# One scan of 1024 columns per state, and other steps for the projection and output units of a group

## The chip, the cores and the metric

The kernel runs on one core of one Trainium2 chip. The metric is the device time of one execution in microseconds (us), lower is better. Engines are named as in the profile: PE (TensorE matmul) and PEld (its weight load), DVE (VectorE), ACT (ScalarE), POOL (GpSimd), SP (SyncE, which issues the DMAs).

## The reference

A tower block on 8 sequences of 256 tokens with 256 features, all in fp32: a state space kernel makes the tokens, one class token is put ahead of each sequence, a Mamba layer runs over the tokens, and a mixture of 8 experts (top 2) closes the block. The change is in the Mamba layer alone:

```python
xz = x @ in_proj_w.T;  x_inner, z = split(xz, 2)
xc = silu(conv4(x_inner) + conv_b)                 # 512 channels
x_dbl = xc @ x_proj_w.T                            # 1 + 16 + 16 columns: dt, B, C
dt = softplus(x_dbl[..., :1] @ dt_proj_w.T + dt_proj_b)
dA = exp(dt * A);  dBx = dt * B * xc               # per channel and state, 16 states
h = dA_t * h + dBx_t;  y_t = sum_n h * C_t         # scan over the tokens
y = (y + D * xc) * silu(z);  out = layernorm(y @ out_proj_w.T + x)
```

The class token is the first of its sequence and the same for all 8, so the state behind it (`h0`, channels by states) is computed once, ahead of the layer, and every sequence starts its scan from it.

## The kernel before

The program has three stages: the state space kernel and the class token (to about 105 us), the Mamba layer (to about 763 us), and the experts. The Mamba stage works through 8 groups, one per sequence. A group has 256 tokens (`GT`) and 512 channels in 4 blocks of 128 partitions (`KD`), and it is scanned in 16 steps, one per state n.

In the step of state n the five engines do this, each in its own program (functions `scan` of each engine):

- POOL makes `bx` two steps ahead: `dtxt` (dt times xc, tokens on the partitions) times B of this state (L708), two instructions, one for each half (c) of 128 tokens. It also adds part of the outputs into `yp` (L716).
- PE transposes `bx` to channels into a pair of PSUM banks (`to_channels`, L1042, 8 transposes of 128x128), one step ahead, and transposes the scan's result back to tokens (`to_time`, L1060, 8 transposes into banks 4 and 5), one step behind. `to_time(n-1)` comes first in PE's step n, `to_channels(n+1)` second. A step of PE can begin when scan n-1 has ended.
- ACT makes `da = exp(A dt)` for state n+1 (L801, four instructions of 256 columns), and then, for the 11 states in `APART`, copies one token half of the result times C to `cy` (L820).
- DVE scans: four `tensor_tensor_scan` of 256 columns, one per channel block, each with its initial value from `h0` (L931). It then adds the result of state n-1 times C into `yt` (L946): one token half for the states in `APART`, two for 2, 6, 10 and 14, none for 0.

Beside the scan of group g every engine also does, at steps fixed in the table `TURNS`, the units of the projection of group g+1 (function `project`: layer norm, in_proj, convolution, silu, x_proj, dt, transposes of dtx) and those of the finish of group g-1 (function `finish`: gate, out_proj, layer norms, router logits). In each step the order on an engine is scan, finish, project. All engines take their instructions in program order, so a unit that waits holds what stands behind it, the next step's part of the scan too. PE's projection units share one PSUM bank: a unit may start when ACT has taken the unit ahead of it in `P_UNITS` (`room`). Its output units share another bank. The activation functions of ACT need a table set; silu is in one, exp and ln in another, and `table_set` loads one (L65).

The first projection runs by itself ahead of the first group, the last finish behind the last one.

Names that come up below: `inproj` units xin0, xin1, z0, z1 (8 matmuls each, L1094); xd (x_proj, L1100); dtv0, dtv1 (dt before softplus, L1108), which ACT takes as `absv` and `relv` (L871, L872, two each); `uu` = exp(-absv) (L876), `ww` (POOL, L748), `lw` = ln (L881); `bc`, B and C with tokens on partitions (L879); `fix` and `dt` (DVE, L982 and L986); `ygt`, transposes of the output (L1137); `xtt`, transposes of the normalised tokens (PE L1153, taken by ACT at L891).

Of the kernel before, what the change touches and what calls it, by code (L numbers as in the profile page):

```python
# [23 lines left out]
P = 128  # L24
# [24 lines left out]
def vit_tower_kernel(nc, x, s4, cls, w_in, dpar, dtw_row, w_xp, w_out, ln_rows, w_g, c_fc, c_proj,  # L49
                     ident_in, tri_in, iota_in, tok_in, out):  # L50
    ctx = ExitStack()
    with ctx:
# [455 lines left out]
        with stage:  # L508
            def sa(name, shape, dt=F32):
# [25 lines left out]
            da = sa("da", [P, 4, KD, GT])  # L535
            hs = sa("hs", [P, 2, KD, GT])
# [11 lines left out]
            P_UNITS = "xnt xin0 xin1 z0 z1 xd dtv0 dtv1 bc dtxt0 dtxt1".split()  # L548
# [7 lines left out]
             bt_ready, da_ready, scanned, ht_ready, y0_added, y1_added, cy_ready, yp_added, merged, tu_ready, tu_dve,  # L556
# [4 lines left out]
                "bt_ready da_ready scanned ht_ready y0_added y1_added cy_ready yp_added merged tu_ready tu_dve "  # L561
# [6 lines left out]
                pool=dict(rstdp=1, tap0=(3, 4), one_u=9, rel=9, dtx=11, merge=1, gate=3, rstd2=6, h1=6, rstd3=7),  # L568
                act=dict(xnt=1, xin=(2, 4), silu=(5, 5), xd=6, dtv=(7, 8), u=8, lnw=9, dtxt=(12, 13), xtt=9, logit=10),
                dve=dict(stats1=0, xn=1, conv=(3, 4), fix=9, dt=10, yg=(1, 2), o=5, ln2=5, stats3=7, xt=8),  # L570
                pe=dict(xnt=1, inproj=(2, 3, 4, 5), xd=5, dtv=(6, 7), bc=9, dtxt=(12, 13), ygt=(1, 1), out=4, xtt=9, logit=10))
# [111 lines left out]
            def _(pool):  # L683
                turn = TURNS["pool"]
                g_ = nc.gpsimd
                g_.memset(xin[:, :, 0:TAPS - 1], 0.0).then_inc(edge_ready, 1)

# [12 lines left out]
                def bx_of(g, s, n):  # L700

                    it = g * NS + n
                    wait(pool, bt_ready, 2 * (it - 3))
# [24 lines left out]
                def project(g, s, n):  # L728
# [24 lines left out]
                    if n == turn["dtx"]:  # L753
                        pool.wait_ge(dt_ready, g + 1)
                        g_.tensor_tensor(dtx[:, :, :], dt[:, s, :, :], xc[:, s, :, :], ALU.mult).then_inc(dtx_ready, 1)

# [33 lines left out]
            def _(act):  # L790
# [3 lines left out]
                def da_of(g, s, n):  # L794
# [3 lines left out]
                    for k in range(KD):  # L798
                        if k % 2 == 0:
                            wait(act, scanned, 2 * (it - 4) + k // 2 + 1)  # L800
                        ins = a(da[:, n % 4, k, :], dt[:, s, k, :], ACT.Exp, scale=neg_a[:, k, n:n + 1])  # L801
                        if k % 2:
                            ins.then_inc(da_ready, 1)
# [28 lines left out]
                def project(g, s, n):  # L832
# [17 lines left out]
                    for kk in range(2):  # L850
# [4 lines left out]
                        unit(f"z{kk}")  # L855
                        wait(act, gated, g - 1)
                        a(zs[:, s, 2 * kk:2 * kk + 2, :], P_BANK[:, :].rearrange("p (k t) -> p k t", k=2), ACT.Silu).then_inc(pu_took, 1)  # L857
# [19 lines left out]
                    if n == turn["lnw"]:  # L877
# [3 lines left out]
                        a(lw[:, :, :], ww[:, :, :], ACT.Ln).then_inc(lnw_ready, 1)  # L881
                    for c in range(2):
# [23 lines left out]
            def _(dve):  # L906
# [16 lines left out]

                def scan_of(g, s, n):
                    it = g * NS + n
                    wait(dve, ht_ready, 2 * (it - 1))
                    for k in range(KD):
                        if k % 2 == 0:
                            dve.wait_ge(bt_ready, 2 * it + k // 2 + 1)
                            dve.wait_ge(da_ready, 2 * it + k // 2 + 1)  # L930
                        ins = v.tensor_tensor_scan(hs[:, n % 2, k, :], da[:, n % 4, k, :],  # L931
                                                   bank[2 * (n % 2) + k // 2][:, (k % 2) * GT:(k % 2 + 1) * GT],
                                                   h0[:, k, n:n + 1], ALU.mult, ALU.add)
                        if k % 2:
                            ins.then_inc(scanned, 1)
# [13 lines left out]
                def scan(g, s, n, first, last):  # L949
                    scan_of(g, s, n)  # L950
                    if n >= 1:
# [70 lines left out]
                def flush(g, s, front):  # L1022
                    if not front:
                        add_of(g, s, NS - 1)
# [668 lines left out]
```

## Time and profile before

| | us |
|---|---|
| time of the kernel, median of 3 (1064.77 to 1066.77) | 1066.34 |
| the profiled execution, its own time | 1066.48 |
| its span | 1064.7 |
| DVE busy in the span | 849.0 (80%) |
| PE busy | 766.9 (72%) |
| POOL busy | 685.5 (64%) |
| ACT busy | 506.1 (48%) |

The span is what the profile covers of one execution; the 1.8 us between it and the execution's time lie around it. The page cuts the span into 40 slices and shows each engine's busy share in tenths. DVE stands at 9 in slices 7 to 26, the Mamba stage; PE stands at 9 in the last ten, the experts. The mean granted clock of TensorE is 0.888 of its full 2.4 GHz. The chain that ended last is followed back from the end, and as printed it covers only the part from 764 us on: PE lines of the experts.

### The profile page before, as it was taken

To read this page: it belongs to the slowest core of one execution; us is meant where nothing else is said; L and a number is where in the kernel's file an instruction comes from. 1 tells how busy PE (TensorE), PEld (TensorE's weight loads), DVE (VectorE), ACT (ScalarE), POOL (GpSimd) and SP (SyncE) were. 2 spreads that over 40 slices of the span, in tenths; PEclk is the share of its full clock that TensorE was granted. 3 is DMA by queue.
4 is the path that set the end of the run, shared out by engine and by line. 5 is a ranking of instruction groups with operands and counts; after the bars stand their busy time and mean duration, and the time that the engine had idled before them with its cause. 6 is when DMAs were issued, how large, how long until landed. Compare 5 with 4: busy or idle time off the path is not lost. (4 is left out here: it accounts for less than half of the span.)

```text
span 1064.7 us, 18935 instructions
## 1 busy us (share of the span) xinstructions
PE 766.9 (72%) x5998; PEld 687.3 (65%) x5998; DVE 849.0 (80%) x1456; ACT 506.1 (48%) x1140; POOL 685.5 (64%) x734
## 2 busy tenths in 40 slices
PE   0545537777687687687686787764238999999998
PEld 0545326666575575576576666653128999999998
DVE  7996229999999999999999999995496655665652
ACT  2101246766757657557566667651005433344431
POOL 4863145775975865947757758773327577777773
PEclk9995659899998998988998988987558999999999
DMA  4011100000001001001001000000204333424320
GB/s 139 3 39 42 41 0 30 0 2 23 29 1 51 3 0 49 1 10 40 3 10 40 1 30 10 2 21 0 98 23 127 111 100 123 137 86 134 100 66 29
DMA packets 36565, 46.62 MB, mean 44 GB/s; under 512 B 14119, under 2 KB 27325, under 8 KB 36227
## 3 DMA queue, kind: packets, MB, share of 16 engines
q1 hardware_dynamic: 29570, 33.07, 9.6%
q0 software_dynamic: 6912, 12.66, 3.9%
q8 instruction: 27, 0.44, 0.2%
q14 instruction: 56, 0.45, 0.1%
HBM read 33.57 MB, written 11.81 MB: 43 GB/s over the span
## 5 line engine op out<-in xcount | busy, mean ns | idle before, releaser
L931 DVE TENSOR_TENSOR_SCAN hs<-da,h,bank 128x256 f32<-128x256 f32 x512 | 339.4, 724 | 10.6 <-PE bank L1042 8.9
L1060 PE MATMUL bank<-ident,hs 128*128 128x128 f32 x1024 | 157.0, 300 | 104.4 <-DVE yt L946 104.0
L801 ACT ACTIVATE da<-dt,neg_a 128x256 f32<-128x256 f32 x512 | 215.3, 503 | 0.7 <-DVE hs L931 0.4
L1060 PEld LDWEIGHTS bank<-ident,hs 128*128 128x128 f32 x1024 | 126.3, 154 | 133.2 <-DVE hs L931 113.4
L708 POOL TENSOR_SCALAR bx<-dtxt,bc 128x512 f32<-128x512 f32 x256 | 185.2, 738 | 12.8 <-ACT dtxt L886 6.0
L1042 PE MATMUL bank<-ident,bx 128*128 128x128 f32 x1024 | 150.9, 297 | 3.3 <-POOL bx L708 3.2
L1611 PE MATMUL bank<-w2s,hts 128*112 128x256 f32 x1152 | 139.3, 281 | 0.0
L1042 PEld LDWEIGHTS bank<-ident,bx 128*128 128x128 f32 x1024 | 132.5, 156 | 6.1 <-POOL bx L708 3.4
L1611 PEld LDWEIGHTS bank<-w2s,hts 128*112 128x112 f32 x1152 | 135.3, 175 | 0.1
L716 POOL TENSOR_TENSOR yp<-yp,cy 128x512 f32<-128x512 f32 x80 | 102.2, 1278 | 31.1 <-ACT cy L820 30.9
L1596 PE MATMUL bank<-xes,w1s 128*128 128x306 f32 (+1 forms) x768 | 116.3, 312 | 4.4 <-DVE xes L1437 4.4
L1596 PEld LDWEIGHTS bank<-xes,w1s 128*128 128x128 f32 x768 | 115.0, 191 | 4.5 <-issue 4.5
L820 ACT ACTIVATE cy<-bank,bc 128x512 f32<-128x512 f32 x80 | 54.8, 685 | 118.1 <-PE bank L1060 118.1
L946 DVE SCALAR_TENSOR_TENSOR yt<-bank,bc,yt 128x512 f32<-128x512 f32 x152 | 107.9, 727 | 0.3 <-PE bank L1060 0.3
L1458 DVE TENSOR_TENSOR hts<-ht,hts 128x336 fp32r<-128x336 f32 (+1 forms) x128 | 77.2, 634 | 29.1 <-ACT ht L1309 28.3
L1308 ACT ACTIVATE hts<-bank 128x336 fp32r<-128x336 f32 (+1 forms) x128 | 56.3, 440 | 63.9 <-PE bank L1596 56.9
L1094 PE MATMUL bank<-xnt,win 128*128 128x256 f32 x256 | 72.1, 432 | 19.5 <-ACT zs L857 17.0
L1535 POOL DMA_INDIRECT out<-eo,idx x48 | 50.6, 1055 | 52.0 <-DVE eo L1469 45.5
L1469 DVE SCALAR_TENSOR_TENSOR eo<-bank,wslot,acc 112x256 f32<-112x256 f32 x48 | 22.7, 481 | 69.1 <-PE bank L1611 55.0
L1522 POOL DMA_INDIRECT xr<-xt_scr,idx x48 | 52.4, 1091 | 33.0 <-issue 30.8
L1094 PEld LDWEIGHTS bank<-xnt,win 128*128 128x128 f32 x256 | 52.6, 214 | 31.1 <-ACT zs L857 19.1
L973 DVE SCALAR_TENSOR_TENSOR cv<-xin,par,cv 128x256 f32<-128x256 f32 x96 | 62.4, 690 | 10.2 <-POOL cv L742 9.0
(230 smaller groups left out, 1157.8 us busy)
## 6 DMA issues: line engine op xcount, KB each, us to landing
w<-in_c_fc SPq DMA_DIRECT2D x8, 1024.0 KB, 5.3
w<-in_c_proj SPq DMA_DIRECT2D x8, 1024.0 KB, 5.9
k_scr<-k_sb SPq DMA_DIRECT2D x8, 256.0 KB, 2.6
k_in<-k_scr SPq DMA_DIRECT2D x64, 32.0 KB, 2.2
x_res<-xn SPq DMA_DIRECT2D x8, 256.0 KB, 2.3
k_res<-k_in SPq DMA_DIRECT2D x8, 256.0 KB, 2.4
out<-h SPq DMA_DIRECT2D x8, 256.0 KB, 2.2
xt_scr<-xt SPq DMA_DIRECT2D x8, 256.0 KB, 2.2
```

Of the source, the lines that this page charges most:

```text
L708: g_.tensor_scalar(bx[:, n % 4, c, :], dtxt[:, s, c, :], bc[:, s, c, n + 1:n + 2], 1.0, ALU.mult, ALU.mult).then_inc(bx_ready, 1)
L716: g_.tensor_tensor(yp[:, s, :], yp[:, s, :], cy[:, i % 2, :], ALU.add).then_inc(yp_added, 1)
L801: ins = a(da[:, n % 4, k, :], dt[:, s, k, :], ACT.Exp, scale=neg_a[:, k, n:n + 1])
L931: ins = v.tensor_tensor_scan(hs[:, n % 2, k, :], da[:, n % 4, k, :], bank[2 * (n % 2) + k // 2][:, (k % 2) * GT:(k % 2 + 1) * GT], h0[:, k ...
L946: v.scalar_tensor_tensor(yt[:, s, c, :], bank[4 + c][:, :], scale, yt[:, s, c, :], ALU.mult, ALU.add)\
L973: ins = v.scalar_tensor_tensor(cv[:, k, :], xin[:, k, 1 + tap:1 + tap + GT], conv_w[:, k, tap:tap + 1], cv[:, k, :], ALU.mult, ALU.add)
L1042: last = nc.tensor.transpose(b[:, i * GT + c * P:i * GT + (c + 1) * P], bx[:, n % 4, c, k * P:(k + 1) * P], ident[:, :])
L1060: last = nc.tensor.transpose(bank[4 + c][:, k * P:(k + 1) * P], hs[:, n % 2, k, c * P:(c + 1) * P], ident[:, :])
L1094: last = mm(P_BANK[:, i * GT:(i + 1) * GT], win[:, j, cols], xnt[:, j, :], start=(j == 0), stop=(j == KL - 1))
L1458: v.tensor_tensor(hts[:, 1, f, HALVES[h]], ht[:, i % 4, 0:n], hts[:, 0, f, HALVES[h]], ALU.subtract)\
L1596: last = mm(bank[2 + i % 4][:, 0:n], w1s[:, w, j, f * P:(f + 1) * P], xes[:, x, j, HALVES[h]], start=(step == 0), stop=(step == len(produc ...
L1611: product = mm(bank[6 + m % 2][0:SLOT_P, 0:L], hts[:, x, f, m * SLOT_P:(m + 1) * SLOT_P], w2s[:, w, f, :], start=(step == 0), stop=(step = ...
```

## The change

The four scans of a state become one scan of 1024 columns. So that no block runs over into the next, the first column of each block in `da` is zero (POOL clears it once; ACT writes columns 1 to 255 only). What the initial value did before is now added to the first column of `bx` in PSUM by a small DVE instruction on 4 columns (`start_of`), one step ahead of its scan; what it adds, `edge` = exp(A dt of the first token) times `h0` for all 16 states, is made once per group by POOL, ACT and POOL. DVE's `start_of` for state n+1 stands directly behind scan n and waits for all 8 transposes of `to_channels(n+1)`. PE now does `to_channels(n+1)` ahead of `to_time(n-1)`, and the scan signals once per state and not twice.

The table of steps is changed as well. The z units go from PE's steps 4 and 5 to 10 and 11, behind bc in `P_UNITS`; ACT takes both in step 11 with a table load ahead of them and one behind, and keeps the two loads around the silu of xc in step 5. ygt1 goes from PE's step 1 to 2, the out unit is split over steps 4 and 5, and x_proj, the dt units, the second layer norm, h1, the third layer norm, xtt and logit come one to two steps later.

```diff
+e_in = sa("e_in", [P, KD, NS])
+e_out = sa("e_out", [P, KD, NS])
+edge = sa("edge", [P, 2, KD, NS])
...
-P_UNITS = "xnt xin0 xin1 z0 z1 xd dtv0 dtv1 bc dtxt0 dtxt1".split()
+P_UNITS = "xnt xin0 xin1 xd dtv0 dtv1 bc z0 z1 dtxt0 dtxt1".split()
...
 TURNS = dict(
-    pool=dict(rstdp=1, tap0=(3, 4), one_u=9, rel=9, dtx=11, merge=1, gate=3, rstd2=6, h1=6, rstd3=7),
-    act=dict(xnt=1, xin=(2, 4), silu=(5, 5), xd=6, dtv=(7, 8), u=8, lnw=9, dtxt=(12, 13), xtt=9, logit=10),
-    dve=dict(stats1=0, xn=1, conv=(3, 4), fix=9, dt=10, yg=(1, 2), o=5, ln2=5, stats3=7, xt=8),
-    pe=dict(xnt=1, inproj=(2, 3, 4, 5), xd=5, dtv=(6, 7), bc=9, dtxt=(12, 13), ygt=(1, 1), out=4, xtt=9, logit=10))
+    pool=dict(rstdp=1, tap0=(3, 4), one_u=10, rel=10, dtx=11, edge=13, merge=1, gate=3, rstd2=6, h1=8, rstd3=9),
+    act=dict(xnt=1, xin=(2, 4), silu=(5, 5), xd=7, dtv=(8, 8), u=9, lnw=10, z=11, edge=12, dtxt=(12, 13), xtt=11, logit=12),
+    dve=dict(stats1=0, xn=1, conv=(3, 4), fix=10, dt=11, yg=(1, 2), o=6, ln2=7, stats3=9, xt=10),
+    pe=dict(xnt=1, inproj=(2, 3, 10, 11), xd=6, dtv=(7, 8), bc=9, dtxt=(12, 13), ygt=(1, 2), out=(4, 5), xtt=11, logit=12))
...
+    g_.memset(da[:, :, :, 0:1], 0.0).then_inc(da_edge, 1)
...
+            g_.tensor_tensor(e_in[:, :, :], neg_a[:, :, :], dt[:, s, :, 0:1].broadcast_to([P, KD, NS]), ALU.mult).then_inc(e_prod, 1)
+        if n == turn["edge"]:
+
+            pool.wait_ge(e_exp, g + 1)
+            g_.tensor_tensor(edge[:, s, :, :], e_out[:, :, :], h0[:, :, :], ALU.mult).then_inc(e_ready, 1)
...
             act.wait_ge(dt_ready, g + 1)
         for k in range(KD):
-            if k % 2 == 0:
-                wait(act, scanned, 2 * (it - 4) + k // 2 + 1)
-            ins = a(da[:, n % 4, k, :], dt[:, s, k, :], ACT.Exp, scale=neg_a[:, k, n:n + 1])
-            if k % 2:
-                ins.then_inc(da_ready, 1)
+            if k == 0:
+                wait(act, scanned, it - 3)
+            ins = a(da[:, n % 4, k, 1:GT], dt[:, s, k, 1:GT], ACT.Exp, scale=neg_a[:, k, n:n + 1])
+        ins.then_inc(da_ready, 1)
 
...
-            unit(f"z{kk}")
-            wait(act, gated, g - 1)
-            a(zs[:, s, 2 * kk:2 * kk + 2, :], P_BANK[:, :].rearrange("p (k t) -> p k t", k=2), ACT.Silu).then_inc(pu_took, 1)
...
+        if n == turn["z"]:
+            table_set(SET_SILU)
+            for kk in range(2):
+                unit(f"z{kk}")
+                wait(act, gated, g - 1)
+                a(zs[:, s, 2 * kk:2 * kk + 2, :], P_BANK[:, :].rearrange("p (k t) -> p k t", k=2), ACT.Silu).then_inc(pu_took, 1)
+            table_set(SET_EXP_LN)
+        if n == turn["edge"]:
+            act.wait_ge(e_prod, g + 1)
+            a(e_out[:, :, :], e_in[:, :, :], ACT.Exp).then_inc(e_exp, 1)
...
+    def start_of(g, s, n):
+
+        it = g * NS + n
+        if n == 0:
+            dve.wait_ge(e_ready, g + 1)
+        dve.wait_ge(bt_ready, it + 1)
+        first = bank_pair[n % 2][:, :].rearrange("p (k t) -> p k t", k=KD)[:, :, 0]
+        v.tensor_tensor(first, first, edge[:, s, :, n], ALU.add).then_inc(started, 1)
+
-        for k in range(KD):
-            if k % 2 == 0:
-                dve.wait_ge(bt_ready, 2 * it + k // 2 + 1)
-                dve.wait_ge(da_ready, 2 * it + k // 2 + 1)
-            ins = v.tensor_tensor_scan(hs[:, n % 2, k, :], da[:, n % 4, k, :],
-                                       bank[2 * (n % 2) + k // 2][:, (k % 2) * GT:(k % 2 + 1) * GT],
-                                       h0[:, k, n:n + 1], ALU.mult, ALU.add)
-            if k % 2:
-                ins.then_inc(scanned, 1)
+        dve.wait_ge(da_ready, it + 1)
+        dve.wait_ge(started, it + 1)
+        v.tensor_tensor_scan(hs[:, n % 2, :, :].rearrange("p k t -> p (k t)"), da[:, n % 4, :, :].rearrange("p k t -> p (k t)"),
+                             bank_pair[n % 2][:, :], 0.0, ALU.mult, ALU.add).then_inc(scanned, 1)
...
+        if n < NS - 1:
+            start_of(g, s, n + 1)
+        elif not last:
+            start_of(g + 1, 1 - s, 0)
...
-        for kk in range(2):
-            b = bank[2 * (n % 2) + kk]
-            wait(pe, scanned, 2 * (it - 2) + kk + 1)
-            for i in range(2):
-                for c in range(CH):
-                    k = 2 * kk + i
-                    last = nc.tensor.transpose(b[:, i * GT + c * P:i * GT + (c + 1) * P],
-                                               bx[:, n % 4, c, k * P:(k + 1) * P], ident[:, :])
-            last.then_inc(bt_ready, 1)
+        wait(pe, scanned, it - 1)
+        for k in range(KD):
+            for c in range(CH):
+                last = nc.tensor.transpose(bank_pair[n % 2][:, k * GT + c * P:k * GT + (c + 1) * P],
+                                           bx[:, n % 4, c, k * P:(k + 1) * P], ident[:, :])
+        last.then_inc(bt_ready, 1)
-        pe.wait_ge(scanned, 2 * (it + 1))
+        pe.wait_ge(scanned, it + 1)
...
+        if n < NS - 1:
+            to_channels(g, s, n + 1)
+        elif not last:
+            to_channels(g + 1, 1 - s, 0)
-        if n < NS - 1:
-            to_channels(g, s, n + 1)
-        elif not last:
-            to_channels(g + 1, 1 - s, 0)
...
-        if n == turn["out"]:
-            pe.wait_ge(tu_dve, NTD * g + 2)
-            pe.wait_ge(gated, g + 1)
-            for c in range(CH):
-                for k in range(KD):
-                    last = mm(T_BANK[:, c * L:(c + 1) * L], yg[:, k, c * P:(c + 1) * P], wout[:, k, :],
-                              start=(k == 0), stop=(k == KD - 1))
-            last.then_inc(tu_ready, 1)
+        for c in range(CH):
+            if n != turn["out"][c]:
+                continue
+            if c == 0:
+                pe.wait_ge(tu_dve, NTD * g + 2)
+                pe.wait_ge(gated, g + 1)
+            for k in range(KD):
+                last = mm(T_BANK[:, c * L:(c + 1) * L], yg[:, k, c * P:(c + 1) * P], wout[:, k, :],
+                          start=(k == 0), stop=(k == KD - 1))
+            if c == CH - 1:
+                last.then_inc(tu_ready, 1)

```

## Rows read from the trace of the kernel before

**Rows 1.** Busy time by stretch (engines in columns, each with its count of instructions); one of eight
```profile
363.00:429.00 66.00, 49.49 (x308) 41.98 (x307) 63.32 (x106) 43.42 (x94) 44.67 (x51) 0.90 0.07 21
```

**Rows 2.** Waits of DVE between 156.5 and 731 us: total, times, longest
```profile
DVE o L921 <- POOL rstd L698: 8.5, 7, 1.2
...
DVE hs L931 <- PE bank L1060: 1.8, 2, 0.9
```

**Rows 3.** Groups of DVE between 156.5 and 731 us: busy, mean ns of one
```profile
L931 DVE TENSOR_TENSOR_SCAN hs<-da,h,bank 128x256 f32<-128x256 f32 x512 | 339.4, 724 | 10.6 <-PE bank L1042 8.9 <-PE bank L1060 1.8
...
L982 DVE SCALAR_TENSOR_TENSOR absv<-ww,uu 128x1024 f32<-128x1024 f32 x7 | 8.5, 1210 | 0.0
```

**Rows 4.** The same view of DVE, from 20 to 105 us
```profile
L362 DVE TENSOR_TENSOR bank<-u,bank 128x1024 f32<-128x1024 f32 x13 | 15.9, 1220 | 0.1
...
L362 DVE TENSOR_TENSOR bank<-u,bank 128x512 f32<-128x512 f32 x5 | 3.4, 690 | 0.1
...
L319 DVE TENSOR_TENSOR c_w<-c_w,c_lw 128x4 f32<-128x4 f32 x1 | 0.2, 161 | 0.0
```

**Rows 5.** Timeline of DVE: start us, us it lasted, what, number of instructions
```profile
452.38 1.08 DVE L921 TENSOR_SCALAR xn<-k_in,mv,rstd 128x256 f32<-128x256 f32 x2
...
485.52 1.38 DVE L946 SCALAR_TENSOR_TENSOR yt<-bank,bc,yt 128x512 f32<-128x512 f32 x2
486.82 0.74 DVE L912 BATCH_NORM_STATS2 st<-h 128x6 f32<-128x256 f32 x2
487.95 2.67 DVE L931 TENSOR_TENSOR_SCAN hs<-da,h,bank 128x256 f32<-128x256 f32 x4
490.53 0.73 DVE L946 SCALAR_TENSOR_TENSOR yt<-bank,bc,yt 128x512 f32<-128x512 f32 x1
491.17 2.18 DVE L921 TENSOR_SCALAR xt<-h,mv,rstd 128x256 f32<-128x256 f32 x2
493.27 2.65 DVE L931 TENSOR_TENSOR_SCAN hs<-da,h,bank 128x256 f32<-128x256 f32 x4
```

**Rows 6.** Timeline of ACT in the same group (idle before and releaser in brackets)
```profile
477.38 1.28 ACT L65 ACT_TABLE_LOAD   x1
...
478.67 1.70 ACT L801 ACTIVATE da<-dt,neg_a 128x256 f32<-128x256 f32 x4
...
484.70 0.46 ACT L871 ACTIVATE absv<-bank,par 128x256 f32<-128x256 f32 x1
...
490.57 1.08 ACT L876 ACTIVATE uu<-absv 128x1024 f32<-128x1024 f32 x1
...
493.46 0.69 ACT L820 ACTIVATE cy<-bank,bc 128x512 f32<-128x512 f32 x1 [0.23 <-PE bank L1060]
...
495.44 0.60 ACT L891 ACTIVATE xtt<-bank 128x512 f32<-128x512 f32 x1 [1.29 <-PE bank L1153]
...
495.94 0.22 ACT L879 ACTIVATE bc<-bank 128x66 f32<-128x66 f32 x1
```

**Rows 7.** Timeline of PE: one unit or eight transposes a row
```profile
117.39 3.78 PE L1094 MATMUL bank<-xnt,win 128*128 128x256 f32 x8 [0.69 <-ACT xnt L838]
...
453.79 1.90 PE L1060 MATMUL bank<-ident,hs 128*128 128x128 f32 x8
...
457.20 1.90 PE L1094 MATMUL bank<-xnt,win 128*128 128x256 f32 x8
...
473.58 3.14 PE L1094 MATMUL bank<-xnt,win 128*128 128x256 f32 x8 [2.33 <-ACT zs L857]
...
477.49 3.62 PE L1100 MATMUL bank<-xc,wxp 128*33 128x256 f32 x8 [0.76 <-ACT zs L857]
...
483.26 1.12 PE L1108 MATMUL bank<-xdt,dtw 1*128 1x256 f32 x4 [0.24 <-ACT xdt L862]
...
506.47 1.04 PE L1042 MATMUL bank<-ident,bx 128*128 128x128 f32 x8
```

**Rows 8.** Stretches of 2 us as in rows 1; the column after POOL is PEclk
```profile
474.00:476.00 2.00, 2.00 (x7) 1.63 (x6) 2.00 (x4) 0.05 (x1) 0.00 (x0) 0.57 0.00 0
```

More of the change, by code:

```diff
@@ L555, in vit_tower_kernel @@
              conv_ready, xc_ready, absv_ready, u_ready, one_u_ready, lnw_ready, rel_fixed, dt_ready, dtx_ready, bx_ready,
-             bt_ready, da_ready, scanned, ht_ready, y0_added, y1_added, cy_ready, yp_added, merged, tu_ready, tu_dve,
+             bt_ready, da_ready, started, da_edge, e_prod, e_exp, e_ready, scanned, ht_ready, y0_added, y1_added, cy_ready, yp_added, merged, tu_ready, tu_dve,
              tu_act, gated, mvt_ready, rstdt_ready, ln2_ready, h1_ready, xt_ready, h1_stored, xt_stored, dve_p, dve_t,
@@ L560, in vit_tower_kernel @@
                 "conv_ready xc_ready absv_ready u_ready one_u_ready lnw_ready rel_fixed dt_ready dtx_ready bx_ready "
-                "bt_ready da_ready scanned ht_ready y0_added y1_added cy_ready yp_added merged tu_ready tu_dve "
+                "bt_ready da_ready started da_edge e_prod e_exp e_ready scanned ht_ready y0_added y1_added cy_ready yp_added merged tu_ready tu_dve "
                 "tu_act gated mvt_ready rstdt_ready ln2_ready h1_ready xt_ready h1_stored xt_stored dve_p dve_t "
@@ L702, in bx_of @@
                     it = g * NS + n
-                    wait(pool, bt_ready, 2 * (it - 3))
+                    wait(pool, bt_ready, it - 3)
                     if n == 0:
@@ L1022, in flush @@
                 def flush(g, s, front):
-                    if not front:
+                    if front:
+                        dve.wait_ge(da_edge, 1)
+                        start_of(0, 0, 0)
+                    else:
                         add_of(g, s, NS - 1)
```

## Prediction

> **What bounds the kernel now.** I read the page first: DVE is at 9 tenths in each slice of the Mamba stage and PE in the experts, so the stage the change touches is DVE's. Busy time in eight stretches of 66 us confirms it: the one shown has DVE at 63.3 of 66 us, PE at 49.5, POOL at 44.7, ACT at 43.4 [rows 1]. DVE's list of waits has only one entry that comes back each group, o waiting for rstd, 1.2 us seven times, and 1.8 us in all for `to_time` [rows 2]. So here a microsecond taken off DVE's program is gained, if nothing else becomes late, and one added by a wait is lost. I then read the timelines of one middle group, engine by engine, for what stands how far from being late [rows 5 to 7]. Below T_n is the moment when scan n ends.
>
> **The scan.** One scan of 256 columns lasts 724 ns [rows 3]. Four in a row last 2.66 us, so they start every 0.645 us (2.66 = 3 x 0.645 + 0.724), and the next instruction starts 2.58 us after the first [rows 5]. Adds on PSUM give the fixed part: 1220 ns for 1024 columns and 690 for 512, that is 1.035 ns a column and 0.16 us fixed [rows 4]. If the scan's fixed part is the same, its rate is (724 - 160)/256 = 2.2 ns a column; with 0.19 fixed it is 2.08. One scan of 1024 then lasts 2.42 or 2.32 us. I take 2.34, and 2.27 from its start to the next. The ends: if a column cost 1.035 ns and the rest of the 724 were fixed, it would be 1.52 us; if nothing fixed went away, 2.58. Gain per step 0.31, ends 1.06 and 0.
>
> The opcode table page of the Trainium skill (DVE: opcode table, instruction layouts, handler registers and perf-mode slots, section 6. Datapath and trigger behaviour) says that `tensor_tensor_scan` feeds its result back and so runs at half throughput. By it a column costs twice that of the add, 2.07 ns, which is near my value and speaks against the 1.52.
>
> **The start.** It is one more DVE instruction per state. 128x4 lasts 161 ns in SBUF [rows 4]; in a row 0.08 of it overlaps (0.724 against 0.645), so 0.08 at least; it reads and writes PSUM with a stride, so up to twice 0.161 less that, 0.24. I take 0.13. Its own wait for the scan's input is hidden behind the add that follows. Net gain per step 0.31 - 0.13 = 0.18, per group 2.9.
>
> **The waits that go.** With o in step 6 and the second norm in step 7, rstd has a whole scan to arrive: 1.2 us per group gained. `to_time` waits: 0.2 per group. Together 4.3 us per full group. There are six full groups (1 to 6); group 0 has no finish, group 7 no projection.
>
> **What becomes late: z.** Before, ACT took z0 and z1 in step 5, between waits. Now this chain lies between bc and da of state 13, and most of it is handed back and forth between PE and ACT. From the end of bc: z0 on PE 1.9 at full clock [rows 7], of which 1.7 until the next may issue; `to_channels(12)` and `to_time(10)` 0.8 each (8 transposes are 1.04 with their tail); xtt 0.6; ACT takes xtt 0.6, loads the silu table 1.28, takes z0 0.6; z1 on PE 1.9; ACT takes it 0.6, loads exp 1.28, and does the four exps of da(13) 1.70 [rows 6, 7]. With some 0.5 for six handoffs this is 1.7 + 1.6 + 0.6 + 0.6 + 1.28 + 0.6 + 1.9 + 0.6 + 1.28 + 1.7 + 0.5 = 12.4 us. The ln and da(12) fit beside PE's part.
>
> When does bc end? From T_7: `to_time(7)` 2.3 (its second half waits for start and two adds, 1.4, then half of 1.04 and handoffs), cy 0.7, absv and relv of dtv0 1.43 (from 484.70 to the next da at 486.13; four instructions of 0.46 overlapping), dtv1 on PE 1.12, the same 1.43 on ACT (both are in ACT's step 8 now), da(10) 1.7, cy 0.7, uu 1.05, da(11) 1.7, cy 0.7, bc 0.2 [rows 6, 7], and 0.5 of handoffs: T_7 + 13.5. DVE meanwhile: step 7 has start, two adds 1.30, norm 0.66; step 8 start and an add 0.64; step 9 these and stats 1.13 [rows 5]; with three scans of 2.27 that is 2.1 + 0.8 + 1.9 + 6.8 = 11.6. So bc ends at T_10 + 1.9.
>
> DVE wants da(13) after: start, add, xt 2.1, fix 1.14 and a scan (6.3 us); start, two adds, dt 1.14 and a scan (4.8); start and an add (0.8) [rows 3, 5]: T_10 + 11.9. It has it at T_10 + 1.9 + 12.4 = 14.3. The stall is 2.4 us per group even with PE at full clock.
>
> PE will hardly be at full clock. It waits for bc with nothing else to do from about T_9 + 2.2 to T_10 + 1.9, some 4 us. In the trace z1 lasted 3.14 us and not 1.90 after PE had idled 2.33 us, and the granted clock of the stretch was 0.57, the mean of a part at 1.2 and a part at 2.4 GHz; after the long idle time in the prologue a unit lasted 3.78 [rows 7, 8]. So z0 is 1.2 to 1.9 longer, and z1, ahead of which PE idles 2.7 us again, 0 to 1.7 longer. The z stall is then 2.4 to 6.0 us; I take 4.8, z0 slow at 1.9 and z1 0.5.
>
> The same stretch holds `start_of(13)`: PE does `to_channels(13)` only after z1, so DVE also waits for it between scan 12 and the add behind it. That wait ends 2 to 3 us ahead of da(13) and is inside the stall.
>
> ScalarE: Activation LUTs in the Trainium skill (section What ACT_TABLE_LOAD costs) counts 1.38 us of drain beside the 1.28 of the load for each switch. The trace disagrees: the load at 477.38 took 1.28 and da started at 478.67, at once [rows 6]. By the page the two loads on the chain would make the stall 2.8 us longer per group and the total about 17 more; I keep to the rows.
>
> **What else becomes late.** Step 2: PE's step 1 ends with the transposes of xn, whose norms end at 453.46, 1.8 us after T_1 (1.9 with the start) [rows 5], so at about T_1 + 2.2; then come `to_channels(3)`, `to_time(1)` and, newly, ygt1, while DVE wants start(3) at T_1 + 4.2, the add at 4.3 and yg1 at 5.0. At full clock this just fits; at the low one, where eight transposes lasted 1.90 in just this place (453.79) [rows 7], ygt1 ends at 6.7. So 0 to 1.9, I take 1.2. Steps 6 to 10: x_proj comes after an idle stretch of PE and lasts 3.62 at the low clock [rows 7]; it is followed by `to_channels(8)`, now needed at T_7 instead of two or more us later, and dtv1 holds PE's step 8 until ACT has taken dtv0, which delays `to_channels(10)` and da(10). 0.2 to 2, I take 0.7. Fix and the first start of a group 0 to 0.6, I take 0.2.
>
> The small instructions of POOL and ACT for `edge` (128x64) are about 0.3 each at most, where POOL idles 21 of 66 us [rows 1], and their chain (dt, e_in, e_out, edge) is done in step 13, two steps before it is wanted. SP's queue: h1 is two steps later, so the loads of the next-but-one group are issued some 10 us later, 25 us ahead of their use; no wait. ACT's 2.6 us of extra loads leave it at 46 of 66, so what costs is their place, not their sum.
>
> **The sum.** Full group: -4.3 + 4.8 + 1.2 + 0.7 + 0.2 = +2.6, six times +15.6. Group 0: -2.9, z stall 3.0 (no xtt between, so z0 is taken while PE still works), others 0.7: +0.8. Group 7: only gains, 16 x 0.18 + 1.2 = -4.1. Prologue: x_proj no longer waits for z1 (-0.6), but PE has idled and does it slowly (3.62 against 1.9, +1.7) [rows 7], and z with its two loads lies partly behind dtx: +1 (0 to +3), in all +2. Finish behind the last group: the same instructions, 0. Total +14.3, on the profiled execution's 1066.48 (0.1 from the median of 1066.34): 1081. PE's waits are worked out with rounded handoffs and each step can catch up a little, so I say **1080**. With every low-clock end the full group is +6.3 and the time 1104; with PE at full clock throughout it is -4.3 + 2.4 + 0.2 = -1.7 and the time 1054.
>
> **The rivals.**
> - *Full clock, or ACT less far behind* (1054). It is decided by when bc ends. If ACT's step 8 runs 2 us earlier, PE's idle time before z0 halves and the clock may stay up. For it: the clock was up in most of the group. Against it: the 13.5 us of ACT hold at any clock. Chance 0.18.
> - *Both chains hidden*: faster, only gains. 6 x 4.3 + 2.9 + 4.1 = 33 less, minus 2 of the prologue: 1035. It decides where da(13) comes before T_10 + 11.9, so the 12.4 us would have to be under 10. The rows give no place for 2.4 us, but DVE's two xt instructions last 2.18 us where two of xn of the same shape last 1.08 [rows 5], so what POOL does at the same time can move it by a microsecond. Chance 0.12.
> - *The scan is much cheaper* (1.52): 0.82 more per step, but then PE and ACT are the bound in the steps with z, and perhaps half of 105 us is kept: about 1025. Chance 0.03.
> - *The change doesn't do what it says*: one scan of 1024 saves nothing, start costs 0.24. 128 x (0.31 + 0.11) = 54 more where DVE is not waiting, about 1120. Chance 0.04.
>
> **How the numbers follow.** The likeliest is slower by z, 0.55, with its own range 1069 to 1100. 0.08 lies near no change. What this measurement can tell from no change is 0.2%, 2 us. Faster 0.33 (0.18, 0.12 and 0.03), same 0.08, slower 0.59. The range from 1046 to 1102 leaves out the two far rivals, most of the fully hidden case and the worst end.
>
> **What would show it.** The scan's rows: 128 of 1024 columns, 2.3 to 2.4 us; start 0.15 to 0.25. DVE's idle time ahead of the scan, put down to ACT's da, some 3 to 6 us once a group in step 13, and ahead of start to PE L1042 in the same place; z0 on PE at 3.1 to 3.8 us after about 4 us of idle time released by bc; the 1.2 us of rstd gone. It is wrong if DVE stays above 62 of 66 us busy, if da(13) is in time, or if z0 and z1 last 1.9 us.

## The result, and the profile after

The changed kernel takes 1085.07 us (median of 4 runs, 1084.63 to 1087.17), the kernel before 1066.26 beside it: 1.0183 times as long, interval 1.0165 to 1.0200. Slower, by 19 us; 1080 was forecast, range 1046 to 1102. The profiled execution took 1087.17 us with a span of 1085.2 (before: 1066.48 and 1064.7).

The page of the changed kernel, its head and busy times (engine, us, share of the span, instructions):

```profile
span 1085.2 us, 18486 instructions
PE 784.0 (72%) x5998; PEld 702.5 (65%) x5998; DVE 828.1 (76%) x1200; ACT 529.7 (49%) x1164; POOL 687.2 (63%) x751
```

DVE was at 849.0 us in 1064.7. It now works 21 us less and the program is 20 us longer, so DVE stands idle some 41 us more. Its groups between 155 and 755 us (busy, mean ns of one, idle before and releaser), to be set against [rows 3]. The last two lines are of the kernel before, same view:

```profile
L953 DVE TENSOR_TENSOR_SCAN hs<-da,bank 128x1024 f32<-128x1024 f32 x128 | 291.4, 2277 | 14.2 <-ACT da L810 9.7 <-issue 4.2
L965 DVE SCALAR_TENSOR_TENSOR yt<-bank,bc,yt 128x512 f32<-128x512 f32 x152 | 110.2, 742 | 11.1 <-PE bank L1083 10.9
L996 DVE SCALAR_TENSOR_TENSOR cv<-xin,par,cv 128x256 f32<-128x256 f32 x84 | 62.1, 778 | 1.0
L946 DVE TENSOR_TENSOR bank<-bank,edge 128x4 f32<-128x4 f32 x128 | 19.6, 153 | 25.0 <-PE bank L1065 24.8
L936 DVE TENSOR_SCALAR xt<-h,mv,rstd 128x256 f32<-128x256 f32 x14 | 14.9, 1104 | 0.0
...
L936 DVE TENSOR_SCALAR o<-o,mv,rstd 128x256 f32<-128x256 f32 x14 | 8.7, 662 | 0.0
```

```profile
L946 DVE SCALAR_TENSOR_TENSOR yt<-bank,bc,yt 128x512 f32<-128x512 f32 x152 | 107.9, 727 | 0.3 <-PE bank L1060 0.3
...
L921 DVE TENSOR_SCALAR xt<-h,mv,rstd 128x256 f32<-128x256 f32 x14 | 13.1, 976 | 0.0
```

The scans went from 339.4 us to 291.4 and the starts cost 19.6, together 28 us less; the rest of DVE's work is 7.5 us longer, 5.0 of it in the convolution (62.1 against 57.1). The 8.5 us of o waiting for rstd are gone. The idle time is in three new places. DVE's list of waits between 150 and 752 us (total, times, longest):

```profile
DVE bank L946 <- PE bank L1065: 24.8, 17, 10.4
DVE yt L965 <- PE bank L1083: 10.9, 27, 0.7
DVE hs L953 <- ACT da L810: 9.7, 8, 1.6
DVE yg L1019 <- PE bank L1160: 5.5, 7, 1.1
DVE hs L953 <- issue: 4.2, 2, 2.4
```

`start_of` waits for `to_channels` (L1065), the adds for `to_time` (L1083), the scan for da. The 10.4 is the first start after the prologue, which stood before as 8.9.

Where in a group the time goes is seen from the start times of the scans. Each entry below is the distance from the start of scan n to the next scan's start, a mean over groups 1 to 6, worked out from the timelines of the profiled executions ("f3" to "g3" are experiments below). That distance is called position n in what follows:

```
n        0    1    2    3    4    5    6    7    8    9   10   11   12   13   14   15   sum
before 4.35 4.36 3.99 7.23 8.00 6.94 3.21 5.00 5.14 4.35 4.34 3.87 3.21 3.21 3.21 4.19 74.61
after  4.11 4.59 5.20 7.12 8.31 2.91 4.83 4.88 2.90 5.03 6.12 4.84 6.25 2.92 2.90 4.29 77.22
f3     4.37 4.65 3.92 7.32 7.46 6.87 3.18 4.85 4.16 4.27 4.27 3.80 3.13 3.14 3.14 4.32 72.85
g1     4.37 4.48 4.74 7.13 7.67 3.14 4.92 4.82 3.14 4.19 6.21 4.93 5.58 3.14 3.14 4.10 75.67
g3     4.37 4.37 4.40 7.13 7.95 6.88 4.04 6.51 4.17 4.27 4.27 5.08 3.13 3.14 3.14 4.31 77.14
```

The span's 20.5 us are then: first scan 3.8 later (156.6 to 160.4), group 0 4.8 longer (65.2 to 70.0), groups 1 to 6 2.6 each and 15.6 in all, group 7 to the end of its last scan 4.1 shorter, and the rest within 0.4. A step with only one add beside the scan (13, 14) went from 3.21 to 2.91; 2, 9 and 12 are longer than the work of DVE in them.

Around da(13) in group 4, the timelines of the changed kernel, PE's, then ACT's and DVE's (start, duration, idle before and releaser):

```profile
514.89 2.00 PE L1117 MATMUL bank<-xnt,win 128*128 128x256 f32 x8 [1.63 <-ACT bc L884]
516.72 1.04 PE L1065 MATMUL bank<-ident,bx 128*128 128x128 f32 x8
...
521.86 3.63 PE L1117 MATMUL bank<-xnt,win 128*128 128x256 f32 x8 [2.79 <-ACT zs L892]
525.32 1.04 PE L1065 MATMUL bank<-ident,bx 128*128 128x128 f32 x8
526.19 1.04 PE L1083 MATMUL bank<-ident,hs 128*128 128x128 f32 x8
...
514.63 0.21 ACT L884 ACTIVATE bc<-bank 128x66 f32<-128x66 f32 x1
...
519.91 1.28 ACT L65 ACT_TABLE_LOAD   x1
521.21 0.60 ACT L892 ACTIVATE zs<-bank 128x512 f32<-128x512 f32 x1
525.52 0.60 ACT L892 ACTIVATE zs<-bank 128x512 f32<-128x512 f32 x1 [3.72 <-PE bank L1117]
526.13 1.28 ACT L65 ACT_TABLE_LOAD   x1
527.43 1.70 ACT L810 ACTIVATE da<-dt,neg_a 128x255 f32<-128x255 f32 x4
...
526.39 0.17 DVE L946 TENSOR_TENSOR bank<-bank,edge 128x4 f32<-128x4 f32 x1 [1.35 <-PE bank L1065]
526.83 0.75 DVE L965 SCALAR_TENSOR_TENSOR yt<-bank,bc,yt 128x512 f32<-128x512 f32 x1 [0.27 <-PE bank L1083]
529.22 2.29 DVE L953 TENSOR_TENSOR_SCAN hs<-da,bank 128x1024 f32<-128x1024 f32 x1 [1.64 <-ACT da L810]
```

bc ends at 514.84, da(13) at 529.13, 14.3 us later, with both z units and both loads between. DVE waits three times for one chain: 1.35 for `to_channels(13)` behind z1, 0.27 for `to_time`, 1.64 for da.

### The profile page after: what moved, and what is told of

Its sections match the earlier page's. It is cut to its first block and busy times, and to the rows that moved or that the text cites. A ratio compares the mean times of both kernels' runs of the same rounds, so it can differ in the third digit from the quotient of the medians.

```text
span 1085.2 us, 18486 instructions
## 1 busy us (share of the span) xinstructions
PE 784.0 (72%) x5998; PEld 702.5 (65%) x5998; DVE 828.1 (76%) x1200; ACT 529.7 (49%) x1164; POOL 687.2 (63%) x751
## 5 line engine op out<-in xcount | busy, mean ns | idle before, releaser
L953 DVE TENSOR_TENSOR_SCAN hs<-da,bank 128x1024 f32<-128x1024 f32 x128 | 291.4, 2277 | 14.2 <-ACT da L810 9.7
L1065 PE MATMUL bank<-ident,bx 128*128 128x128 f32 x1024 | 158.3, 305 | 93.8 <-DVE hs L953 74.3
L810 ACT ACTIVATE da<-dt,neg_a 128x255 f32<-128x255 f32 x512 | 215.5, 501 | 0.3
L1065 PEld LDWEIGHTS bank<-ident,bx 128*128 128x128 f32 x1024 | 132.0, 158 | 120.1 <-issue 70.3
L712 POOL TENSOR_SCALAR bx<-dtxt,bc 128x512 f32<-128x512 f32 x256 | 177.9, 709 | 24.2 <-ACT dtxt L901 13.1
L1083 PE MATMUL bank<-ident,hs 128*128 128x128 f32 x1024 | 154.3, 301 | 3.4 <-DVE yt L965 3.4
L1083 PEld LDWEIGHTS bank<-ident,hs 128*128 128x128 f32 x1024 | 135.0, 158 | 4.6 <-DVE hs L953 3.9
L720 POOL TENSOR_TENSOR yp<-yp,cy 128x512 f32<-128x512 f32 x80 | 109.2, 1365 | 27.1 <-ACT cy L828 26.9
L965 DVE SCALAR_TENSOR_TENSOR yt<-bank,bc,yt 128x512 f32<-128x512 f32 x152 | 110.2, 742 | 11.1 <-PE bank L1083 10.9
L1117 PE MATMUL bank<-xnt,win 128*128 128x256 f32 x256 | 78.3, 460 | 30.3 <-ACT zs L892 17.7
L1334 ACT ACTIVATE hts<-bank 128x336 fp32r<-128x336 f32 (+1 forms) x128 | 56.3, 440 | 64.0 <-PE bank L1622 57.1
L1117 PEld LDWEIGHTS bank<-xnt,win 128*128 128x128 f32 x256 | 56.0, 230 | 43.9 <-ACT zs L892 20.1
L1561 POOL DMA_INDIRECT out<-eo,idx x48 | 50.6, 1054 | 53.0 <-DVE eo L1495 46.8
L996 DVE SCALAR_TENSOR_TENSOR cv<-xin,par,cv 128x256 f32<-128x256 f32 x96 | 67.3, 741 | 10.2 <-POOL cv L746 9.0
```

The costliest lines, as they stand in the source:

```text
L712: g_.tensor_scalar(bx[:, n % 4, c, :], dtxt[:, s, c, :], bc[:, s, c, n + 1:n + 2], 1.0, ALU.mult, ALU.mult).then_inc(bx_ready, 1)
L720: g_.tensor_tensor(yp[:, s, :], yp[:, s, :], cy[:, i % 2, :], ALU.add).then_inc(yp_added, 1)
L810: ins = a(da[:, n % 4, k, 1:GT], dt[:, s, k, 1:GT], ACT.Exp, scale=neg_a[:, k, n:n + 1])
L953: v.tensor_tensor_scan(hs[:, n % 2, :, :].rearrange("p k t -> p (k t)"), da[:, n % 4, :, :].rearrange("p k t -> p (k t)"), bank_pair[n % 2 ...
L965: v.scalar_tensor_tensor(yt[:, s, c, :], bank[4 + c][:, :], scale, yt[:, s, c, :], ALU.mult, ALU.add)\
L996: ins = v.scalar_tensor_tensor(cv[:, k, :], xin[:, k, 1 + tap:1 + tap + GT], conv_w[:, k, tap:tap + 1], cv[:, k, :], ALU.mult, ALU.add)
```

## Experiments

All times are medians of several runs; the ratio, with its 95% interval, is to the kernel before, run beside each.

**Two halves.** The first is the changed kernel with the old TURNS and the old place of z:

```
-P_UNITS = "xnt xin0 xin1 xd dtv0 dtv1 bc z0 z1 dtxt0 dtxt1"
+P_UNITS = "xnt xin0 xin1 z0 z1 xd dtv0 dtv1 bc dtxt0 dtxt1"
+TURNS as before, with edge=13 (pool), edge=12 (act), out=(4, 4) (pe)
```

> The one scan of 1024 columns, its start instruction and PE's new order, with the table of steps (and the place of the z units) of the kernel before. Theory A (the scan is a pure gain and the new table of steps costs more than it): a scan and its start take 2.25 us where four scans took 2.58, 0.33 x 128 = 42 us less; the steps with the convolution and the loop's edges keep some 5 to 8 of it, and the 1.2 us wait for rstd stays in every group. So 1030 to 1038 us. Theory B (start, which waits for all eight transposes straight behind the scan, is what makes DVE wait): the waits of DVE for to_channels and to_time, 25 us more than before in the changed kernel, come here too, and the time is 1055 to 1070.

1079.48 us, 1.0114 (1.0082 to 1.0145). The scan alone, with start and the order that came with it, already costs 12 us; the time is above the ranges of both theories. Position 7 takes 6.9 us against 5.0 before and 11 takes 5.1 against 3.9; neither holds z.

The second has the four scans and the old order on PE, with the new TURNS and units:

> The new table of steps (z in PE's steps 10 and 11 and ACT's 11 with its two table loads, the split of out, the later second and third norm) with the four scans, the old order of PE and no start. Theory A: the wait for da of state 13 appears here too. DVE's steps are 0.3 us longer, so ACT's chain of 14.3 us from bc is met some 1 us later: 2 to 3 us per group with a projection (7) instead of 3.4, step 2 and the steps 8 and 9 1 to 2 more, the prologue 3 more, the rstd wait (8.5) gone: 1080 to 1092 us. Theory B: the table by itself costs little, 1058 to 1068.

1085.47, 1.0192 (1.0136 to 1.0248). Position 11 takes 6.1 us (3.9 before), 10 6.1, 12 4.2. Each half costs most of the whole, so they overlap, and neither "z is all of it" nor "the table alone is to blame" holds.

**z.** The changed kernel with z's units and its silu back in steps 4 and 5, then with z where the change has it but copied without the two table loads (silu(z) is left out):

```
z back:     -inproj=(2, 3, 10, 11), act z=11
            +inproj=(2, 3, 4, 5), z in ACT's step 5 and in P_UNITS as before
no loads:   -table_set(SET_SILU); a(zs, ..., ACT.Silu); table_set(SET_EXP_LN)
            +a(zs, ..., ACT.Copy)
```

> The changed kernel with only the z units put back: PE's steps 4 and 5, ACT's step 5 inside the one silu stretch, ahead of x_proj in the order of the shared bank. Two table loads per group instead of four. Theory A: 3.4 us per group (7) goes, and the prologue's 3 to 4 us: 1085 - 24 - 4 = 1057, range 1050 to 1062; the waits of step 2 and of steps 8 to 10 stay. Theory B (z is not the place): 1078 to 1085.

> The changed kernel, with z taken by a copy in ACT's step 11 and no table load there: the silu of z is left out; every other instruction stays. It tells the two loads from the handing back and forth between PE and ACT. If the loads' length decides: 2.57 us less on the chain, so the wait of 3.4 falls to 0.8 in seven groups, and 2.5 in the prologue: 1063 to 1068. If the chain between PE and ACT decides by its handoffs and PE's low clock (z1 lasted 3.63 us after 2.8 us of idle time, which is there because ACT loads a table): more than the loads' own length goes, z1 returns to 1.9 us, and nothing is left of the wait: 1057 to 1062. If neither: 1080 to 1085.

1071.82, 1.0028 (1.0008 to 1.0047), and 1076.25, 1.0103 (1.0072 to 1.0134). The 6.25 us of position 12 became 2.91 and 2.90. That is 3.3 us a group, 20 in six groups, of which 13 and 9 came off the time (the nine runs of the second lie 12 us apart): position 13 went from 2.92 to 5.11 and 5.24. Both times lie between the ranges of the theories.

Without the loads more than their own 2.56 us goes. In groups 1 to 6 PE idles 1.2 to 1.4 us ahead of z1 and does it in 1.99, where the changed kernel idles 2.6 to 2.8 and takes 2.8 to 3.7, and DVE waits 0.2 us in all for da and not 9.7. So the second branch of that expectation holds for the wait, and not for the time.

At position 13 the next thing is late. With z back, start waits 1.12 us in group 4 for `to_channels(14)`, which waits for `bx` of that state, behind `dtx` and `e_in` on POOL. PE's timeline, then POOL's:

```profile
523.18 0.63 PE L1141 MATMUL bank<-ident,dtx 128*128 128x128 f32 x4
524.62 1.09 PE L1061 MATMUL bank<-ident,bx 128*128 128x128 f32 x8 [0.80 <-POOL bx L712]
...
520.63 2.34 POOL L759 TENSOR_TENSOR dtx<-dt,xc 128x1024 f32<-128x1024 f32 x1
522.93 0.29 POOL L760 TENSOR_TENSOR e_in<-neg_a,dt 128x64 f32<-128x64 f32 x1
523.21 2.70 POOL L712 TENSOR_SCALAR bx<-dtxt,bc 128x512 f32<-128x512 f32 x4
```

**PE's order.** The change puts `to_channels(n+1)` ahead of `to_time(n-1)` on PE, since start(n+1) now wants it early. f1 has the old order and start behind the adds; f2 only the old order; f4 is e3 with f1's edits; f3 is e1 with the old order and each start directly ahead of its own scan:

```
 def scan(g, s, n, first, last):        PE, in f1 to f4
-    to_channels(g, s, n + 1)           (with its end cases)
     to_time(g, s, n - 1)
+    to_channels(g, s, n + 1)
 def scan(g, s, n, first, last):        DVE, f3 alone
+    start_of(g, s, n)
     scan_of(g, s, n)
-    start_of(g, s, n + 1)              (with its end cases)
```

> The changed kernel (1085 us) with one thing altered, the order in which the scan's partners are asked for: PE does to_time(n-1) ahead of to_channels(n+1) again, and DVE's start for the next state stands behind the adds and not ahead of them. Theory A (what eats the scan's gain is that start asks for to_channels(n+1), and so for bx, for PE's slow unit behind which it stands, an add and a unit earlier than the scan did): the waits for L1065 and L1083, 25 us beside the first one, fall to 5 to 10; the z wait for da stays: 1066 to 1074. Theory B (PE's lateness is a matter of its units' length, whatever the order): the waits only change their name, 1080 to 1086.

> The changed kernel with only PE's order put back (to_time ahead of to_channels), start still straight behind the scan. Theory A: to_time waits for an add of DVE, so to_channels comes 1 us later than it need; a step is then scan, start, add with PE's 2 x 0.85 behind that add, still inside 2.9 us, so the plain steps stay at 2.9, but each step in which PE is late gets later by 0.85: 1088 to 1096. Theory B (PE's new order is what costs, since to_time(n-1) waits behind bx and to_channels): 1070 to 1080.

> The one scan alone, with the old table of steps and the old order of PE (as the first experiment, 1079 us, but) start stands straight ahead of its own scan, at the end of the step before. It asks for to_channels exactly when the four scans did. It pays for that with a wait for its own result, 0.15 to 0.25 us per state, so a state's scan and start take 2.4 to 2.5 instead of 2.58: 10 to 25 us less on 128 states, less what the loop's edges and the convolution keep. Theory A: 1044 to 1058, faster than before. Theory B (the one scan or its whole-bank handoff keeps PE and DVE from overlapping: to_channels can't refill a half while the other is scanned): 1068 to 1080.

> z put back into steps 4 and 5 (third experiment, 1072 us) together with the order of f1 (to_time first, start behind the adds), all other steps as in the changed kernel. Theory A: both causes are gone, what stays is the scan's gain and the rstd wait's: 1067 - 42 - 8 and back some 15 for the waits of steps 2, 9 and 13 and for the loop's edges: 1030 to 1045, faster than before. Theory B: 1065 to 1075, as the third experiment.

f1: 1074.85, 1.0076 (1.0052 to 1.0100). f2: 1077.28, 1.0119 (1.0059 to 1.0179); its four runs lie 16 us apart (1067.5 to 1083.5) and the profiled one is the fastest, so the 8 us that it gains on the change are the rougher number. f3: **1055.55, 0.9894 (0.9859 to 0.9929)**, faster than both kernels. f4: 1068.62, 1.0027 (1.0000 to 1.0055), in the range of theory B, and 24 us above that of theory A: position 13 takes 4.7 and 10 still 6.1. So with the rest of the new table in place, z and the order undone together give back the time of before at most, and nothing of what f3 gains.

The timeline of DVE in f3 shows what the late start costs:

```profile
479.73 0.16 DVE L942 TENSOR_TENSOR bank<-bank,edge 128x4 f32<-128x4 f32 x1
480.02 2.29 DVE L949 TENSOR_TENSOR_SCAN hs<-da,bank 128x1024 f32<-128x1024 f32 x1
482.22 1.39 DVE L961 SCALAR_TENSOR_TENSOR yt<-bank,bc,yt 128x512 f32<-128x512 f32 x2
```

The scan starts 0.29 us after the start, for it needs its result; in the changed kernel the instruction behind start follows after 0.05. A plain step is 3.14 there, 0.07 under the four scans, and 2.91 with the early start. Two pairs of runs differ in the place of start alone: with the new table and the old order it changes nothing (f2 1077.28, g1 below 1077.37), with the old table and the new order the early start is 9 us faster (e1 1079.48, g3 below 1088.71).

**From f3, one thing at a time.** g1 adds the whole new table with z, g2 only the second norm in a step of its own (ln2 6, h1 7, stats3 8, xt 9, with xtt and logit after), g3 only the new order on PE, g4 only z (10, 11 on PE, 11 on ACT).

> The changed kernel with start straight ahead of its own scan and PE's old order, so its only differences from f3 (1055.6 us) are the table of steps and the place of z. Theory A (two separate causes, the early start with PE's order, and the table): as the table cost 19 us on the four scans, it costs 15 to 19 here, 1070 to 1075. Theory B (the table was made for the shorter scan and only suffers from the early start): 1045 to 1060.

> f3 (one scan, start last, old order, old table: 1055.6 us) with the second norm in DVE's step 6 instead of 5, and h1, the third norm, xtt and logit each one step later. The wait for rstd, 1.2 us in seven groups, goes: 1046 to 1050. If h1's later store or xt beside fix in step 9 costs what it saves, 1054 to 1058.

> f3 (1055.6 us) with only PE's order as in the change: to_channels(n+1) ahead of to_time(n-1). Theory A (PE's new order costs by itself, since to_time(n-1) then stands behind a bx that POOL delivers late, and DVE's add waits for it): 1060 to 1068. Theory B (only the place of start matters): 1053 to 1057.

> f3 (1055.6 us) with only z moved, as in the change: PE's steps 10 and 11, ACT's step 11 with two table loads more, behind bc in the shared bank; x_proj, dt, bc and the norms stay in their old steps. Theory A (z's place is a cost by itself): bc is one step earlier here than in the changed kernel, so the wait for da of state 13 shrinks from 3.4 us to 0 to 1.5 in seven groups, and the prologue pays 3 us for z: 1058 to 1068. Theory B (z out of steps 4 and 5 frees PE there and is a gain, the cost in the change comes from the later dt units): 1048 to 1056.

g3: 1088.71, 1.0234 (1.0174 to 1.0294), 33 us above f3 for one swapped pair of calls, and 20 above the range of theory A. DVE's waits in g3, and then in f3:

```profile
DVE yt L961 <- PE bank L1075: 24.9, 23, 2.2
DVE bank L942 <- PE bank L1057: 9.8, 1, 9.8
```

```profile
DVE bank L942 <- PE bank L1057: 10.0, 2, 9.8
DVE o L932 <- POOL rstd L702: 8.5, 7, 1.2
DVE yg L1012 <- PE bank L1152: 7.1, 4, 4.5
...
DVE yt L961 <- PE bank L1075: 0.2, 1, 0.2
```

The adds wait 24.9 us for `to_time` where they waited 0.2. One of these waits in g3's timeline, PE first:

```profile
493.80 1.13 PE L1123 MATMUL bank<-xdt,dtw 1*128 1x256 f32 x4 [1.12 <-ACT xdt L870]
494.86 1.97 PE L1057 MATMUL bank<-ident,bx 128*128 128x128 f32 x8
496.62 1.85 PE L1075 MATMUL bank<-ident,hs 128*128 128x128 f32 x8
...
493.24 2.29 DVE L949 TENSOR_TENSOR_SCAN hs<-da,bank 128x1024 f32<-128x1024 f32 x1
497.72 1.54 DVE L961 SCALAR_TENSOR_TENSOR yt<-bank,bc,yt 128x512 f32<-128x512 f32 x2 [2.18 <-PE bank L1075]
```

PE comes late out of dtv0, does `to_channels(8)` in 1.97 us, and only then the `to_time` for which DVE is already waiting. The granted clock from 495.0 to 496.5 was 0.50, so these are transposes at 1.2 GHz (1.04 at 2.4). In f3 `to_time` goes first at the same point and nothing waits.

In other places PE stands idle for POOL's `bx`, and `to_time` stands behind that wait too. PE's waits from 150 to 735 us, in g3 and then in f3:

```profile
PE bank L1057 <- POOL bx L712: 48.7, 23, 4.5
```

```profile
PE bank L1057 <- POOL bx L712: 4.4, 5, 2.3
```

In group 4 of g3 PE idles 3.78 us for `bx` up to 513.63, takes 1.97 for `to_channels` and then 1.91 for `to_time`, for which DVE waits 0.98. So theory A of this run had the path right and its size too small. From 157 to 715 us the granted clock is 0.88 in g3 and 0.93 in f3; how much of the 33 us is the order itself and how much the lower clock was not separated.

g1: 1077.37, 1.0113 (1.0080 to 1.0146), 22 us above f3: the table's price when the order is out of the way. By the means above a group is 2.8 us longer, 17 in six, and group 0 adds 4.9. In positions 5 to 12 it is 2.4: rstd gives 1.2 back, z's wait takes 2.4 (5.58 against 3.14), xt and fix in one step take 0.9 more than f3's work for both (6.21 against 3.14 + 1.01 + 1.14), since the two xt instructions have become 0.9 slower, and the step of the second norm 0.4. Position 2 adds 0.8, with ygt1 in it.

g4: 1059.40, 0.9934 (0.9906 to 0.9962), 4 us above f3; da is waited for 3.6 us, seven times. g2: 1058.87, 0.9925 (0.9897 to 0.9954), no faster than f3 although the 1.2 us of rstd are gone: xt is 0.9 us a group slower again and o 0.4. Its rows of DVE, and then f3's:

```profile
L932 DVE TENSOR_SCALAR xt<-h,mv,rstd 128x256 f32<-128x256 f32 x14 | 13.8, 1027 | 0.0
L932 DVE TENSOR_SCALAR o<-o,mv,rstd 128x256 f32<-128x256 f32 x14 | 7.6, 583 | 0.0
```

```profile
L932 DVE TENSOR_SCALAR xt<-h,mv,rstd 128x256 f32<-128x256 f32 x14 | 7.8, 596 | 0.0
L932 DVE TENSOR_SCALAR o<-o,mv,rstd 128x256 f32<-128x256 f32 x14 | 5.1, 410 | 8.5 <-POOL rstd L702 8.5
```

So about half of what f3 wins on the kernel before (10 us of span) goes with xt and not with the scan: xt takes 13.1 us before and 7.8 here. It is the same code, at another moment of POOL's program. First the changed kernel in group 4, then f3:

```profile
514.72 2.15 DVE L936 TENSOR_SCALAR xt<-h,mv,rstd 128x256 f32<-128x256 f32 x2
...
514.41 1.27 POOL L720 TENSOR_TENSOR yp<-yp,cy 128x512 f32<-128x512 f32 x1
...
515.65 1.08 POOL L752 TENSOR_SCALAR ww<-uu 128x1024 f32<-128x1024 f32 x1
```

```profile
487.71 1.11 DVE L932 TENSOR_SCALAR xt<-h,mv,rstd 128x256 f32<-128x256 f32 x2
...
485.94 2.73 POOL L712 TENSOR_SCALAR bx<-dtxt,bc 128x512 f32<-128x512 f32 x4
```

xt beside POOL's yp (two tensors read) lasts twice as long as beside bx (one tensor and a scalar). It was 2.18 in [rows 5] as well, with yp from 491.89. In the changed kernel ww, also of one tensor, lies beside xt for 1.08 us. In group 7 bx stands in the place of ww: there xt takes 1.98 us beside 1.13 of yp and 0.88 of bx, and in g1 and g2 1.68 beside 0.82 of yp and 0.88 of bx, where it is 2.02 beside 0.82 of yp and 1.08 of ww. So most of the length goes with yp, and some with ww. That is read from the timelines; no run moved yp alone.

## Why the prediction was right or wrong

**The direction and the size were right; the sum that gave them was right by luck.** +2.6 a group was forecast and +2.6 measured, but from other terms: the gain was 1.7 too small (4.3 for 6.0) and the losses too (6.9 for 8.6).

**The step that failed: what PE's new order does to the adds was priced at nothing, step 2 apart.** The prediction priced `to_channels` being wanted earlier (1.2 in step 2, part of 0.7 in steps 6 to 10) and took the 0.2 us of `to_time` waits as a gain in every group. Outside step 2 it never asked who stands behind the `to_channels` that moved forward, nor whether POOL's `bx` is there for it. The swap costs 33 us on f3 and about 8 in the changed kernel. The changed kernel's adds wait 10.9 us, 27 times, where 0.3 was, and its PE waits 15.0 us for `bx`, 12 times, where 3.2 was, 4 times.

**Scan and start: sized too small.** 2277 ns and 2.20 to the next were measured, 2.34 and 2.27 forecast; start takes 153 ns, 0.05 to the next, forecast 0.13. The net gain is 0.30 a step and not 0.18: 4.8 a group, not 2.9. The rate is (2277 - 724)/768 = 2.02 ns a column, 1.95 times the 1.035 of an add [rows 4]. With this the trace agrees with the opcode table page of the Trainium skill (section 6. Datapath and trigger behaviour), by which the scan runs at half throughput.

**The waits that go: rstd right,** 1.2 us seven times, gone. In g2 the same gain alone was lost again, most of it to xt and o.

**z: right place, right releaser, too large.** Position 12 waits 6.25 - 2.91 = 3.3 us and not 4.8 (forecast range 2.4 to 6.0). DVE wanted da(13) at T_10 + 11.8 (11.9 forecast). bc ended at T_10 + 0.75 and not 1.9, so PE idled only 1.63 us ahead of z0 and did it in 2.00, at 2.4 GHz; z1, after 2.79, took 3.63 at a granted clock of 0.50 (from 522 to 525 us). The two were forecast the other way round. From T_10 to the end of da(13) it took 15.0 us, 16.7 forecast. And the stall is worth less than its length: taking it away showed the wait at 13 behind it. Moving z alone onto f3 cost 4 us, not 20, but there the stall itself is short: all waits for da come to 3.6 us. For the 1.38 us of drain beside a table load that ScalarE: Activation LUTs in the Trainium skill (What ACT_TABLE_LOAD costs) counts, the trace again shows nothing: load at 526.13, 1.28 long, da at 527.43.

**Step 2 about right, the rest too small.** Step 2 was forecast at 1.2 and is 5.20 against 3.68 where nothing waits (group 5), 1.5. The rest was forecast at 0.9 (0.7 in steps 6 to 10, 0.2 for fix and the first start) and is 3.8; position 9 alone is 1.0 over its work (2.91 + 1.13).

**Group 0 was forecast at +0.8 and is +4.8,** positions 7, 9 and 11 at 5.7, 5.75 and 6.1. There start waits 1.68, 1.26 and 0.34 us for `to_channels`, and da(10) is 0.97 late; z's stall, forecast at 3.0, is 0.9 (3.79 at position 12). The prologue gave 3.8 and not 2, group 7 the forecast 4.1, the finish nothing.

**The accounts of a group.** Gained: 16 x 0.30 + 1.2 = 6.0. Lost: 8.6, of which z 3.3, step 2 1.5, position 9 1.0, the conv steps 0.8 (together they are as long as before though each holds a scan that saves 0.3: DVE's conv instructions take 62.1 us against 57.1, and why was not isolated), position 1 0.5, and about 1.5 in 7, 10, 11 and 15.

**What stays open.** A kernel with the early start, the old order and the old table was not run: f3 pays 0.23 us a step for the late start, so such a kernel may be faster still, but in f2, which has the two first, start waits 34.2 us for PE, 25 times, 10.4 of it ahead of the first scan. How much of the table's 22 us is xt beside POOL, and how much x_proj and dtv one step later, was read from positions and not isolated. The rival with PE at full clock (1054) was half right on the clock and wrong on the time; in the hidden-chain rival (1035) da is never late, as in f3, which leaves z where it was and has no wait for da, at 1055.6.

## What to carry to other kernels

When an instruction is put ahead of another on an in-order engine, price the one that it pushed back: who waits for it, how far from late it stands, what the new one itself waits for, and how long the new one takes at the low clock, not at the high one. A saved instruction's gain stays only where its engine is the last to arrive in that step, so make such a change alone, with order and stages untouched, and move stages one at a time: here the scan without them won 1.1%, about half of it by luck of xt's timing, and none of the extra moves tried on it made it faster. A stall that is removed can be worth less than its length, here 13 and 9 us of 20, when the next wait stands right behind it; the same position table shows it one column on.

## What was unexpected of the hardware

- An instruction of 128x4 in PSUM occupies DVE for 0.05 us if the next does not need it, and 0.29 if it does.
- z0, issued after 1.63 us of idle time, ran at 2.4 GHz (2.00 us, granted clock 1.00) and z1, after 2.79, at 1.2 GHz (3.63, 0.50), 7 us apart. Without the two table loads z1 comes after 1.2 to 1.4 us and takes 1.99.
- The scan is hardly touched by what POOL does (all 128 in the changed kernel take 2.25 to 2.29 us), but the two xt instructions of a group take 1.1 us or 2.2, depending on what POOL runs beside them.
- The same kernel can scatter: the runs of f2 lie 16 us apart, of g3 12, of f3 and the changed kernel 2.5. No run here says why.
- The step over the loop's back edge costs DVE up to 2.4 us in which it waits for nothing that the profile shows; position 15 of groups 2 and 4 was 4.8 and 4.9 before (3.87 in the others) and 5.4 and 6.1 after (3.56).
